# Gated cross-attention and expert layer: value products with V stationary and split exponentials moving

## The diff under test

V is split in a high and a low fp32r part and becomes the stationary operand, 32 columns wide. The transposed exponentials are split too, high on ScalarE and low on VectorE, and are the moving operand, 256 columns for the first key tile and 128 for the second, in three terms. The values run two heads behind the transposes, with three buffers of parts. The result is transposed, heads on partitions, and two heads are copied out of PSUM at a time, in turn by ScalarE and VectorE. The sums come from the exponentials' accumulation on ScalarE; their inverses are widened by GpSimd, transposed by TensorE where the attention's output was transposed before, and multiplied in. V's bias is added there. x, the context and the router's rows have one buffer instead of two, K's parts are half as large, the first row's queries are stacked by ScalarE's queue, and the products that filled TensorE's pauses in the last row (keep_running) are gone.

```diff
+BEHIND = 2
-        xin = [sb(f"xin{p}", [P, TPB, D]) for p in range(2)]
-        cin = [sb(f"cin{p}", [P, TPB, D]) for p in range(2)]
+        xin = [sb("xin", [P, TPB, D])] * 2
+        cin = [sb("cin", [P, TPB, D])] * 2
-        V = [sb(f"V{p}", [P, TPB, HEADS, VW]) for p in range(2)]
+        V = [sb(f"V{p}", [P, TPB, 2, HEADS, DH], F32R) for p in range(2)]
-        ET = [sb(f"ET{p}", [P, 3 * P]) for p in range(2)]
+        ET = {s: [sb(f"ET_{s}{p}", [P, 3 * P], F32R) for p in range(BEHIND + 1)] for s in ("hi", "lo")}
...
 # gpsimd
+                    pool.wait_ge(sums_inv, i)
+                    pool.tensor_copy(e_wide[:], e_inv[:, :, :, None].to_broadcast([P, TPB, HEADS, DH])).then_inc(
+                        sums_wide, 1)
...
 # scalar
+                act.activation(E[e][:, 0:P], E[e][:, 0:P], ACT.Exp, bias=least[e][:, 0:1], scale=-1.0,
+                               accum_out=e_sum[i % 2][:, 0, h:h + 1])
+                act.activation(E[e][:, P:3 * P], E[e][:, P:3 * P], ACT.Exp, bias=least[e][:, 1:2], scale=-1.0,
+                               accum_out=e_sum[i % 2][:, 1, h:h + 1]).then_inc(e_done, 1)
+            def keep_pair(i, p, pair):
+                act.wait_ge(pv_done, HEADS * i + 2 * pair + 2)
+                wait(act, attn_set, 2 * (i - 2) + pair // HPB + 1)
+                for a in range(2):
+                    j = (2 * pair + a) % HPB
+                    ins = act.activation(attn[p][j * DH:(j + 1) * DH, 2 * pair // HPB, :],
+                                         O[pair % 2][0:DH, a * SEQ:(a + 1) * SEQ], ACT.Copy)
+                ins.then_inc(kept[pair % 2], 1)
+                if what in ("V0", "V1"):
+                    act.activation(V[q][:, t, 0, :, :], w[:, :].rearrange("p (h v) -> p h v", v=DH),
+                                   ACT.Copy).then_inc(v_hi, 1)
+                if what in ("AT0", "AT1"):
+                    act.wait_ge(attn_set, 2 * (i - 1) + f + 1)
+                    for c in range(2):
+                        ins = act.activation(aT[0][:, k + c, :], now[:, c * SEQ:(c + 1) * SEQ], ACT.Identity,
+                                             bias=bv[:, k + c:k + c + 1])
+                    ins.then_inc(a_hi, 1)
...
 # vector
+            def low_part(g, e):
+                dve.wait_ge(et_done, g + 1)
+                of = g % (BEHIND + 1)
+                dve.tensor_tensor(ET["lo"][of][:], PT[e][:, 0:3 * P], ET["hi"][of][:].bitcast(F32),
+                                  ALU.subtract).then_inc(el_done, 1)
+                if what in ("AT0", "AT1"):
+                    dve.wait_ge(filled[bank], n)
+                    dve.tensor_tensor(now[:].rearrange("p (k s) -> p k s", k=2), attn[q][:, k:k + 2, :], two,
+                                      ALU.mult).then_inc(attn_set, 1)
+                    dve.wait_ge(a_hi, 2 * (i - 1) + f + 1)
+                    dve.sem_inc(drained[bank])
+                    for c in range(2):
+                        ins = dve.scalar_tensor_tensor(out=aT[1][:, k + c, :], in0=now[:, c * SEQ:(c + 1) * SEQ],
+                                                       scalar=bv[:, k + c:k + c + 1],
+                                                       in1=aT[0][:, k + c, :].bitcast(F32), op0=ALU.add,
+                                                       op1=ALU.subtract)
...
 # tensor
-                et, v = ET[n % 2], V[p]
-                pe.matmul(o[:, at0:at0 + VW], et[:, 0:P], v[:, 0, n, :], start=True, stop=True)
-                pe.matmul(o[:, at1:at1 + VW], et[:, P:2 * P], v[:, 0, n, :], start=True, stop=False)
-                pe.matmul(o[:, at1:at1 + VW], et[:, 2 * P:3 * P], v[:, 1, n, :], start=False,
-                          stop=True).then_inc(pv_done, 1)
+                for x, e in ((0, e_hi), (1, e_hi), (0, e_lo)):
+                    pe.matmul(o, V[p][:, 0, x, n, :], e[:, 0:2 * P], start=(e is e_hi and x == 0), stop=True,
+                              skip_group_check=True)
+                    ins = pe.matmul(o[:, P:2 * P], V[p][:, 1, x, n, :], e[:, 2 * P:3 * P], start=False, stop=True,
+                                    skip_group_check=True)
+                ins.then_inc(pv_done, 1)
...
-                    if n > 0:
-                        values_of(i, p, n - 1)
+                    if n >= BEHIND:
+                        values_of(i, p, n - BEHIND)
-                    if n % HPB != 0 and i == BATCH - 1:
-                        keep_running((n - 1) // HPB, 2)
```

More of the change, by code:

```diff
@@ L162, in attention_phase @@
         bk = sb("bk", [P, KB])
-        bv = sb("bv", [P, D])
+        bv = sb("bv", [P, KB])
         bo = sb("bo", [P, D])
@@ L194, in attention_phase @@
         QT = {s: sb(f"QT_{s}", [P, KB, SEQ], F32R) for s in ("hi", "lo")}
-        KT = {s: sb(f"KT_{s}", [P, KB, SEQ], F32R) for s in ("hi", "lo")}
+        KT = {s: sb(f"KT_{s}", [P, KB // 2, SEQ], F32R) for s in ("hi", "lo")}
         qk = sb("qk", [P, 2, SEQ])
@@ L199, in attention_phase @@
         KS = sb("K_stacked", [len(STACK[0]) * DH, HPB, KB, SEQ], F32R)
-        V = [sb(f"V{p}", [P, TPB, HEADS, VW]) for p in range(2)]
+        V = [sb(f"V{p}", [P, TPB, 2, HEADS, DH], F32R) for p in range(2)]
         E = [sb(f"E{p}", [P, 3 * P]) for p in range(2)]
-        ET = [sb(f"ET{p}", [P, 3 * P]) for p in range(2)]
+        ET = {s: [sb(f"ET_{s}{p}", [P, 3 * P], F32R) for p in range(BEHIND + 1)] for s in ("hi", "lo")}
         least = [sb(f"least{p}", [P, 2]) for p in range(2)]
-        attn = [sb(f"attn{p}", [P, TPB, D]) for p in range(2)]
-        rsum = sb("rsum", [P, TPB * HPB])
-        rows = [sb(f"rows{p}", [P, TPB, ROW]) for p in range(2)]
+        attn = [sb(f"attn{p}", [P, KB, SEQ]) for p in range(2)]
+        now = sb("now", [P, D])
+        e_sum = [sb(f"e_sum{p}", [P, TPB, HEADS]) for p in range(2)]
+        e_inv = sb("e_inv", [P, TPB, HEADS])
+        e_wide = sb("e_wide", [P, TPB, HEADS, DH])
+        rows = [sb("rows", [P, TPB, ROW])] * 2
         xn2T = sb("xn2T", [P, TPB, KB, P])
@@ L238, in attention_phase @@
         qk_full, qk_hi, qk_lo = map(sem, ("qk_full", "qk_hi", "qk_lo"))
-        stacked = [sem(f"stacked{n}") for n in range(2)]
-        STACKED = 16 * 2 * len(STACK[0]) * HPB
+        q_stacked = [sem(f"q_stacked{n}") for n in range(2)]
+        k_stacked = [sem(f"k_stacked{n}") for n in range(2)]
+        STACKED = 16 * len(STACK[0]) * HPB
         xb_ready = sem("xb_ready")
@@ L243, in attention_phase @@
             sem, ("s_done", "least_done", "e_done", "t_done", "et_done", "pv_done"))
-        sums_inv, norm_done = sem("sums_inv"), sem("norm_done")
+        sums_inv, sums_wide = sem("sums_inv"), sem("sums_wide")
+        el_done, kept = sem("el_done"), [sem(f"kept{n}") for n in range(2)]
+        v_hi = sem("v_hi")
+        attn_set, a_ready = sem("attn_set"), sem("a_ready")
         r_max, r_exp, r_tot, r_inv, prob_ready, score_kept = map(
@@ L301, in stack @@
                         for j in range(HPB):
-                            head = parts[part_][j * DH:(j + 1) * DH, fbs, :]
+                            head = parts[part_][j * DH:(j + 1) * DH, slice(0, KB // 2) if to is KS else fbs, :]
                             sp.dma_start(to[n * DH:(n + 1) * DH, j, fbs, :].bitcast(F32),
-                                         head.bitcast(F32)).then_inc(stacked[half], 16)
+                                         head.bitcast(F32)).then_inc((k_stacked if to is KS else q_stacked)[half], 16)
             def step(i, p, h):
@@ L375, in norm2 @@
                     return
-                if t == 0 and exists(b - 2):
-                    pool.wait_ge(rows_stored[p], 16 * h)
+                if t == 0 and b > 0:
+                    pool.wait_ge(rows_stored[1 - p], 16 * ((b - 1) // 2 + 1))
                 pool.sem_inc(waited)
@@ L417, in evacuate @@
                 two = w[:, :].rearrange("p (k s) -> p k s", k=2)
-                if what in ("XT0", "XT1", "CT0", "CT1", "AT0", "AT1"):
+                if what in ("V0", "V1"):
+                    t = int(what[-1])
+                    act.wait_ge(filled[bank], n)
+                    if t == 0 and exists(b - 2):
+                        act.wait_ge(pv_done, HEADS * (b - 1))
+                    act.activation(V[q][:, t, 0, :, :], w[:, :].rearrange("p (h v) -> p h v", v=DH),
+                                   ACT.Copy).then_inc(v_hi, 1)
+                if what in ("AT0", "AT1"):
+                    f = int(what[-1])
+                    k = 2 * f
+                    if what == "AT0" and exists(i - 2):
+                        wait_filled(act, i - 2, "O1")
+                    act.wait_ge(attn_set, 2 * (i - 1) + f + 1)
[3 more added lines that the diff above has]
+                    ins.then_inc(a_hi, 1)
+                if what in ("XT0", "XT1", "CT0", "CT1"):
                     k = 2 * int(what[-1])
-                    to, s_hi = {"X": (xnT, x_hi), "C": (cT, c_hi), "A": (aT, a_hi)}[what[0]]
+                    to, s_hi = {"X": (xnT, x_hi), "C": (cT, c_hi)}[what[0]]
```

(113 more changed lines are left out.)

50 lines of the change are left out of this document (26 added, 24 removed).

## What the kernel has to compute

```python
# x, ctx: (16, 256, 512) fp32; 16 heads of 32
Q = ln(x) @ wq.T + bq;  K = ctx @ wk.T + bk;  V = ctx @ wv.T + bv
scores = einsum("bhqd,bhkd->bhqk", Q, K) / sqrt(32)
attn = softmax(where(causal, scores, -inf))
x = x + tanh(g_xattn) * (einsum("bhqk,bhkd->bhqd", attn, V) @ wo.T + bo)
# then a router (8 experts, each takes its 1024 best tokens) and
# x = x + tanh(g_ffn) * scatter_add(G * (gelu(x_in @ W1 + b1) @ W2 + b2))
```

## The kernel as it stood

| | |
|---|---|
| median of three | 2283.96 us |
| the profiled execution, its time and its span | 2286.16 us, 2284.3 us |
| busy over the span | PE 2166.4 us (95%), DVE 1409.3 (62%), ACT 1243.0 (54%), POOL 411.0 (18%) |
| mean granted clock | 0.974 |
| transposes of the exponentials (L658), 768 | 130.9 us, 6.2 us idle before them |
| exponentials of 128 columns (L408), 256 | 102.2 us, mean 399 ns |
| copies ET (L464), 256 | 124.4 us, mean 486 ns |

### One profiled run, no edit

How to read it: one execution, slowest core, us unless ns; L and a number is a source line. 1 busy time by engine, 2 the same in 40 slices (tenths; PEclk the granted TensorE clock), 3 DMA queues, 4 the chain that set the end, 5 groups by cost and what they waited for, 6 DMA issues and landing times. The chain is left out here.

```text
span 2284.3 us, 37384 instructions
## 1 busy us (share of the span) xinstructions
PE 2166.4 (95%) x12327; PEld 1873.7 (82%) x12327; DVE 1409.3 (62%) x3395; ACT 1243.0 (54%) x2349; POOL 411.0 (18%) x375
## 2 busy tenths in 40 slices
PE   5999999999999962999999999999999999999997
PEld 4999999999999861788888888888888888888886
DVE  3455555555555457757757757757757757757654
ACT  3566666665666522546546546546546546546543
POOL 2122232222322121002102102102102102102102
PEclk9899999999999975999999999999999999999999
DMA  4334444444434311235335335325324324324314
GB/s 152 93 111 139 123 116 116 118 136 126 119 113 118 104 67 47 61 97 125 76 101 125 81 96 125 89 88 125 93 86 123 93 88 121 93 88 120 97 51 97
DMA packets 147728, 236.27 MB, mean 103 GB/s; under 512 B 21312, under 2 KB 54224, under 8 KB 147536
## 3 DMA queue, kind: packets, MB, share of 16 engines
q1 hardware_dynamic: 132880, 199.50, 30.0%
q0 software_dynamic: 14656, 34.37, 8.3%
HBM read 149.77 MB, written 33.69 MB: 80 GB/s over the span
## 5 line engine op out<-in xcount | busy, mean ns | idle before, releaser
L1802 PE MATMUL bank<-w_hi,h_hi 128*128 128x512 f32 x1024 | 401.6, 392 | 2.9 <-DVE w_lo L1573 2.9
L1802 PE MATMUL bank<-w_hi,h_lo 128*128 128x512 f32 x1024 | 398.7, 389 | 0.0
L1802 PE MATMUL bank<-w_lo,h_hi 128*128 128x512 f32 x1024 | 398.5, 389 | 0.0
L1792 PE MATMUL bank<-x_hi,w_hi 128*128 128x512 f32 x896 | 355.2, 396 | 11.8 <-DVE x_lo L1512 7.8
L1792 PE MATMUL bank<-x_hi,w_lo 128*128 128x512 f32 x896 | 350.1, 391 | 0.0
L1792 PE MATMUL bank<-x_lo,w_hi 128*128 128x512 f32 x896 | 349.9, 390 | 0.0
L490 DVE CUSTOM_DVE_ANT_0 E<-bank,mask 128x128 f32<-128x128 f32 (+1 forms) x512 | 162.1, 354 | 215.5 <-PE bank L649 213.7
L464 ACT ACTIVATE ET<-bank 128x384 f32<-128x384 f32 x256 | 124.4, 486 | 203.7 <-PE bank L658 203.5
L1802 PEld LDWEIGHTS bank<-w_hi,h_hi 128*128 128x128 f32 x1024 | 192.3, 188 | 44.4 <-DVE h_lo L1581 4.8
L1802 PEld LDWEIGHTS bank<-w_hi,h_lo 128*128 128x128 f32 x1024 | 192.2, 188 | 40.3
L1802 PEld LDWEIGHTS bank<-w_lo,h_hi 128*128 128x128 f32 x1024 | 192.4, 188 | 38.8
(11 more groups left out here) (236 smaller groups left out, 4639.7 us busy)
## 6 DMA issues: line engine op xcount, KB each, us to landing
w_raw<-in_L_ffn_W SPq DMA_DIRECT2D x256, 256.0 KB, 2.7
w_raw<-in_L_ffn_W SPq DMA_DIRECT2D x64, 512.0 KB, 4.9
K_stacked<-KT_hi SPq DMA_DIRECT2D x256, 64.0 KB, 2.6
Q_stacked<-QT_hi SPq DMA_DIRECT2D x256, 64.0 KB, 2.0
token_rows<-rows SPq DMA_DIRECT2D x16, 520.0 KB, 3.0
xin<-in_x SPq DMA_DIRECT2D x16, 512.0 KB, 4.2
cin<-in_ctx SPq DMA_DIRECT2D x16, 512.0 KB, 4.8
K_stacked<-KT_lo SPq DMA_DIRECT2D x128, 64.0 KB, 2.4
```

The lines of the kernel that those rows point to most:

```text
L1792: ins = pe.matmul(ACC[at][:, :], l[:, k, :], r[:, x, k, :], start=(at in OPEN and i == 0), stop=(i == 5), skip_group_check=True)
L1802: return pe.matmul((R, Q)[th][t][:, :], x[s % RING][:, cols], w[s % RING][:, :], start=(m == 0 and n == 0), stop=(m == HB - 1 and n == 2))
```

## A guess before measuring

TensorE was taken to bound the changed stages: 2284 us before, minus 31 for the value products, minus 4 for the second queue and dropped warming products, plus 24 of stalls, gave 2273 us, range 2246 to 2312.

## Timing with the edit

Slower: a run takes 5.2% more time than it did.

| | before | after |
|---|---|---|
| median | 2282.97 us | 2404.05 us (2402.01 to 2408.82, 4 runs) |
| ratio, 95% interval | | 1.0523 [1.0505, 1.0542] |
| span of the profiled execution | 2284.3 us | 2400.0 us |

The account below looks back on a forecast made before the run.

Parts of the forecast that it names:

- That TensorE bounds the stages: In the stages that change, TensorE was taken as the bound: busy 199.38 of 200 us, ScalarE 125.21, VectorE 107.13.
- That the new products take 0.12 us a head less than the old ones: A head's value products: 0.54 us instead of about 0.66, saving 0.12 us a head, 31 us over 256 heads.
- a second queue for the first queries and the missing warming products: First queries' copies leave by a second queue and the warming products go: perhaps 4 us saved.
- The load: Per row, ScalarE gains about 8 us, ending near 38 us of 46; VectorE gains about 11 us, to 37.
- the price of the stall: Around heads 3 to 5, ScalarE's 11.4 us plus waits against TensorE's 9.6: some 1.5 us a row, 24 us back.
- The rival of a chain that falls behind at other heads as well: Parts' chain late beyond heads 3 to 5: TensorE stalls 4 us a row, 64 us, 2313 us; slower overall had 0.36.
- The other rival: Narrow weight loads may not hide: at 0.11 us for each 128-column product the saving is gone; no chance of its own.

## Looking back

### Why the prediction was wrong

The main cause of the loss is that the work moved off TensorE came back as chains between ScalarE and VectorE, at whose end TensorE waits. The largest single link is the context's, the attention's output on its way to the output projection: multiply by the inverses on VectorE, high part on ScalarE, low part on VectorE, twice a row, with the output projection behind it and the bank freed only after the high part. With the same instructions but no wait of the high part for the multiply the kernel took 2350.7 us instead of 2404.1, 53 us of the 118 to 121 lost. Leaving out the copies of the products' results out of PSUM as well gave 35 us, leaving out the sums and V's split after that 24 us. These three make 113 us; the kernel without all of it, but with the new products, is at 1.0025 of the one before. The run without the wait does the same work, so its 53 us are the cost of waiting in line. The other two took work away with the waits, so that their 59 us are shown to come from this work, and are put down to the place where it stood only by which steps moved.

Point by point (a row has 16 steps, one a head, from one head's scores to the next):

- That TensorE bounds the stages: right. It was busy 199.38 of 200 us before, and every us that it waits is in the time.
- That the new products take 0.12 us a head less than the old ones: wrong. A head's products take 0.61 us from start to start, the old ones took 0.59, and not the 0.54 and 0.66 of the forecast: the first of the new ones behind the transposes takes 0.20 us instead of 0.12, and the first of the old ones took 0.14 instead of 0.22. The narrow loads hide, as forecast. That a step without waits still went from 2.62 to 2.54 us, 0.08 us a head and 20 us in all instead of 31, comes from the instructions around them, which is luck: from the first transpose of the exponentials to the first product it is 0.25 us instead of 0.33. No run shows why. The Trainium skill, TensorE: Matmul & The Clock Gate, LDWEIGHTS, says that a load's time goes by the columns of the stationary operand; the trace agrees in direction, 0.11 us for 32 columns against 0.19 us for 128, and not in proportion.
- That a second queue for the first queries and the missing warming products (matmuls that only fill TensorE's pauses) bring 4 us: wrong. The first scores start 1.1 us later. The wait for the stacked queries ahead of them was 4.7 us, and 2.6 us once V was evacuated by one copy, so the queue was worth some 2 us by these waits; but with the change V's high part stands on ScalarE behind these very transfers, and TensorE waits 5.2 us for V. The stage behind the last row takes 38.9 us instead of 29.3, with waits of 3.1 us for the widened inverses and 5.2 us for the context's low part, which nothing hides there, where there was one of 0.85 us, and most of the first twelve matmuls behind the second wait come 0.43 us apart instead of 0.23. Whether the missing warming products add to it wasn't tried.
- The load: the forecast of ScalarE's and VectorE's busy time in a row was near, 38 and 37 us; measured are 36.7 and 36.2.
- The step that failed is the price of the stall, "some 1.5 us a row". It was the difference of two sums for heads 3 to 5, 11.4 us of ScalarE's work and 9.6 of TensorE's, "plus waits" that were named and never sized; and the difference is 1.8, not 1.5. Measured are 6 to 7.5 us more a row, with 1.3 us saved on top: over 7 us of stall. Of the two sums TensorE's was right, 9.55 us in steps 3 to 5, and ScalarE's was not: it is busy 7.04 us there, and 11.11 us against TensorE's 13.65 with step 6 taken in. By these loads TensorE would not wait. Nor does load explain the size: with the accumulator reads taken off ScalarE (two of 0.19 us a head by the profile, 0.18 us a head in its order, since they overlap the exponentials) only 13 us came back, and with one wait gone and no work 53. What had to be added up was the chain: 0.69 + 0.91 + 0.88 us from multiply to low part, 2.83 us from start to use as measured, and the 2.85 us that the multiply stood behind other work after its transposes began. That makes 5.7 us, and TensorE ran out of other work 3.6 us after those transposes began; the difference is the wait of 2.06 us. The old chain had two links, high part and low part.
- Nor was the clock in the sum. In ten of thirteen rows the wait of about 2 us goes with a stretch at the 1.2 GHz level, in which a 512-column product takes 0.43 us instead of 0.23. Most rows with it took 55.0 to 55.4 us and rows without it 53.7 to 53.9, so it costs some 1.5 us. With the long wait gone the granted clock was 1.00 again; that is some 16 of the 53 us. The Trainium skill, TensorE: Matmul & The Clock Gate, What's actually happening, names the same two levels, lowered when the array idles; the trace agrees in those ten rows, 0.52 mean right behind the wait, and not in the three with the same wait and no fall.
- The rival of a chain that falls behind at other heads as well, 4 us a row and 2313 us, named the right mechanism and was also too small. It saw the stall at more heads than 3 to 5, and that is so for 0, 6, 11 and 12, but the most of it is in steps 5 and 6. The other rival, that the narrow loads don't hide, didn't come.

The Trainium skill, Perfetto Trace Analysis, Optimizing Scalar/DVE Operations, says that where these engines aren't saturated but cause bubbles on others, breaking work up may let it end sooner. This case's trace has that picture, both idle a third of the time with TensorE waiting; the cure of smaller pieces was not tried here.

### What to carry to other kernels

When work leaves the engine that never waits, price the chain that returns to it, link by link and with what stands ahead in each in-order queue, not the load of the engines that take it over. An operand that is made by A, then B, then A stands in A's queue twice and in B's once, so let the two parts be made from one source. Look too whether a buffer is released only behind a later link, as the bank was here; an earlier release was not tried by itself. An engine that issues transfers is not free for its copies: behind the first queries' transfers V's copy came late and TensorE waited 5.2 us, against some 2 us that the second queue brought. Two thirds busy is no proof of room: here nearly half of the loss went with one wait and no work.

### What the runs showed that was not expected

- A high and low pair needn't start from the finished value: with the high part taken from the undivided output and the low part from the divided one less that high part, the two still add up to the divided value, and a serial link is gone for 53 us. The price is precision, and it was not measured: the low part is then no small remainder, it is itself held in fp32r, and the product of the two low parts is left out of the output projection.
- The same wait did not always lower the clock. A wait of 2.05 us with one of about 0.9 us ahead of it went with a stretch at half clock in ten rows (0.52 mean over 2.6 us in one) and not in three; with a longest wait of 1.2 us there was none between 110 and 800 us. The kernel before has one stretch at half clock at 150 us (granted clock 0.50) right behind 10 us in which TensorE was busy all the time, so a wait is not the only thing that goes ahead of a fall.
- An accumulating exponential on ScalarE has a read of its own behind it, whatever its width:

```profile
512.77 0.19 ACT L423 ACTIVATION_READ_ACCUMULATOR E<-E,least 128x1 f32 x1
...
513.26 0.19 ACT L425 ACTIVATION_READ_ACCUMULATOR E<-E,least 128x1 f32 x1
```

In the engine's order it costs about half of that, since it overlaps the exponential: the second exponential starts 0.40 us behind the first (512.46 and 512.86), before the change 0.30.
